# One small DVE step placed later, and matrix work spread differently between two sorts

## The diff under test

It has three parts.

1. The table of expert chunks. Ahead of exchange 0 there are 13 in place of 14. The single chunks behind exchanges 1, 3, 5, 7, 9 and 11 are gone. Behind exchange 13 there are 11 in place of 8. Behind 15, 17, 19 and 21 there is one each as before, and new are one each behind 23 and 25 and two behind 27. The sum is 32 in both.
2. `over_experts` may now cross the border between the two image pairs (chunk 16): it makes one loop for each pair, where it made one in all. Of the 11 chunks behind exchange 13, the first stands alone, two are a loop of one turn and eight are a loop of four.
3. The place of the mending row is worked out in a function `place_fix`, called behind `edge_scans(0, 1)`.

```diff
-EXPERT_CHUNKS = {-1: 14, 1: 1, 3: 1, 5: 1, 7: 1, 9: 1, 11: 1, 13: 8, 15: 1, 17: 1, 19: 1, 21: 1}
+EXPERT_CHUNKS = {-1: 13, 13: 11, 15: 1, 17: 1, 19: 1, 21: 1, 23: 1, 25: 1, 27: 2}
@@ over_experts
-            if lo < hi:
-                assert first // CHUNKS == (hi - 1) // CHUNKS
-                with engine.Fori(lo // 2, hi // 2) as g2:
-                    for u in (0, 1):
-                        step(2 * g2 + u, u, g2, first // CHUNKS)
+            for q in range(PAIRS):
+                a, b = max(lo, q * CHUNKS), min(hi, (q + 1) * CHUNKS)
+                if a < b:
+                    with engine.Fori(a // 2, b // 2) as g2:
+                        for u in (0, 1):
+                            step(2 * g2 + u, u, g2, q)
@@ vector engine
+            def place_fix():
+                dve.memset(fixs[:, :], 0.0)
+                dve.wait_ge(end_found, 16)
+                dve.tensor_scalar(e_(3), endf[:, :], 1.0, None, ALU.subtract)
...
+                dve.tensor_scalar(edge_i[:, 7:8], e_(7), SKIP, None, ALU.add).then_inc(fix_placed, 1)
+                flush()
...
-            dve.memset(fixs[:, :], 0.0)
-            dve.wait_ge(end_found, 16)
-            dve.tensor_scalar(e_(3), endf[:, :], 1.0, None, ALU.subtract)
...
                     edge_scans(k, u)
+                    if (k, u) == (0, 1):
+                        place_fix()
```

More of the change, by code:

```diff
@@ L1671, in heads @@
                 return v.rearrange("p t (h e) -> p t h e", e=EXPERTS)
+            def place_fix():
+                dve.memset(fixs[:, :], 0.0)
+                dve.wait_ge(end_found, 16)
+                dve.tensor_scalar(e_(3), endf[:, :], 1.0, None, ALU.subtract)
+                dve.tensor_tensor(e_(4), e_(0), e_(2), ALU.is_equal)
+                dve.tensor_scalar(e_(5), e_(0), float(M), None, ALU.is_lt)
+                dve.tensor_scalar(e_(6), partf[:, :], 1.0, c_(4), ALU.add, ALU.mult)
+                dve.tensor_scalar(e_(7), partf[:, :], c_(5), None, ALU.mult)
+                flush()
+                dve.tensor_tensor(e_(4), e_(4), e_(5), ALU.mult)
+                dve.tensor_tensor(e_(6), e_(3), e_(6), ALU.is_lt)
+                dve.scalar_tensor_tensor(out=e_(7), in0=e_(3), scalar=-SKIP, in1=e_(7), op0=ALU.add, op1=ALU.add)
+                flush()
+                dve.tensor_tensor(e_(4), e_(4), e_(6), ALU.mult)
+                flush()
+                dve.tensor_tensor(e_(7), e_(7), e_(4), ALU.mult)
+                flush()
+                dve.tensor_scalar(edge_i[:, 7:8], e_(7), SKIP, None, ALU.add).then_inc(fix_placed, 1)
+                flush()
             def own_terms():
```

## What the kernel has to compute

```python
e = leaky_relu(a_src[src] + a_dst[dst], 0.2)
e_max = segment_max(e, dst); ee = exp(e - e_max[dst])
alpha = ee / (segment_sum(ee, dst)[dst] + 1e-16)
agg = segment_sum(h[src] * alpha[:, :, None], dst)     # per token
scores = layernorm(agg + b_gat).mean over heads        # 4 per token
topk_s, topk_i = top_k(scores, 2); w = softmax(topk_s)
for ei in range(4):
    g = where(topk_i == ei, w, 0).sum(-1)
    out += g * (gelu(t @ W1[ei] + b1[ei]) @ W2[ei] + b2[ei])
x = t + out
```

## The kernel as it stood

| what | us |
|---|---|
| median of 3 runs (lowest, highest) | 3124.36 (3124.16, 3129.34) |
| profiled execution, its own time | 3121.95 |
| its span | 3120.2 |
| DVE busy | 1894.8 (61%) |
| POOL busy | 1338.0 (43%) |
| PE busy | 1012.3 (32%) |
| ACT busy | 688.0 (22%) |

### Profiler output for the unedited kernel

How to read it: one execution, slowest core, us unless ns; L and a number is a source line. 1 busy time by engine, 2 the same in 40 slices (tenths; PEclk the granted TensorE clock), 3 DMA queues, 4 the chain that set the end, 5 groups by cost and what they waited for, 6 DMA issues and landing times.

```text
span 3120.2 us, 21657 instructions
## 1 busy us (share of the span) xinstructions
PE 1012.3 (32%) x4867; PEld 680.5 (22%) x4867; DVE 1894.8 (61%) x3889; ACT 688.0 (22%) x1494; POOL 1338.0 (43%) x1344
## 2 busy tenths in 40 slices
PE   6777774999765007900741000000000000000000
PEld 3455442666544004600430000000000000000000
DVE  5999999997899771099995566111611111003788
ACT  3555552444333003300320000000000000000344
POOL 0000000000000027777047777777776777773750
PEclk9767775999877558955775555555555555555555
DMA  2222329822100101211111112112141221112567
GB/s 56 69 70 74 78 71 363 223 78 74 48 34 21 29 21 56 76 18 9 35 48 32 22 19 23 22 19 23 27 42 18 30 31 8 22 18 82 167 200 229
DMA packets 233361, 201.33 MB, mean 65 GB/s; under 512 B 76687, under 2 KB 181421, under 8 KB 232766
## 3 DMA queue, kind: packets, MB, share of 16 engines
q1 hardware_dynamic: 160112, 113.12, 13.3%
q0 software_dynamic: 49856, 44.80, 8.4%
q10 hardware_dynamic: 23314, 42.60, 3.9%
HBM read 93.52 MB, written 106.87 MB: 64 GB/s over the span
## 4 chain that ended last, share of the span: by engine, by line
POOL 34%; DVE 21%; issue 14%; PE 12%; DVEq 12%; DMA 4%; ACT 2%; SPq 0%; ACTq 0%; POOLq 0%
POOL sb_rows_g L695 29%; DVE sb_xi L1554 5%; DVE sb_xi L1561 4%; DVEq L1570 4%; POOL scr_adst_at_starts L699 4%; PE bank L924 4%; PE bank L914 3%; DVE sb_inv L1258 2%; DVEq L1289 2%; PE bank L840 2%; DVEq L1279 2%; DMA out_x<-sb_y_new 1%; PE bank L903 1%; DVE sb_stats L1231 1%; DVEq L1600 1%
## 5 line engine op out<-in xcount | busy, mean ns | idle before, releaser
L695 POOL DMA_INDIRECT sb_rows_g<-scr_node,sb_srcs x1024 | 1029.9, 1006 | 414.9 <-issue 311.7
L1561 DVE TENSOR_TENSOR sb_xi<-sb_xi 128x512 f32<-128x512 f32 (+2 forms) x852 | 429.1, 570 | 35.8 <-ACT sb_xi L1073 20.3
L1809 DVE TENSOR_TENSOR sb_score<-sb_rows_g,sb_df 128x256 f32<-128x256 f32 x16 | 7.0, 434 | 676.7 <-DMA sb_rows_g<-scr_node,sb_srcs 676.4
L903 PE MATMUL bank<-sb_ident,sb_xi 128*128 128x128 f32 x448 | 100.1, 412 | 532.9 <-DVE sb_xi L1555 327.9
L914 PE MATMUL bank<-sb_tnT_in,sb_w 128*128 128x512 f32 x512 | 246.2, 635 | 63.8 <-DVE sb_sinks L1657 37.7
L695 POOL DMA_INDIRECT sb_hid_y<-scr_level,sb_row_at x8 | 8.0, 995 | 597.9 <-DVE sb_row_at L1317 595.7
L924 PE MATMUL bank<-sb_w,sb_hid_y 128*128 128x128 f32 x2048 | 262.6, 282 | 0.0
L1554 DVE TENSOR_TENSOR sb_xi<-sb_xi 128x1024 f32<-128x1024 f32 (+2 forms) x258 | 243.5, 944 | 25.4 <-ACT sb_xi L1078 8.8
L1555 DVE TENSOR_TENSOR sb_xi<-sb_xi 128x1024 f32<-128x1024 f32 (+2 forms) x258 | 244.8, 949 | 0.0
L924 PEld LDWEIGHTS bank<-sb_w,sb_hid_y 128*128 128x128 f32 x2048 | 238.2, 192 | 29.0 <-issue 29.0
L1111 ACT ACTIVATE sb_ex<-sb_ex 128x512 f32<-128x512 f32 x16 | 10.1, 629 | 968.9 <-DVE sb_ex L1822 968.9
(11 more groups left out here) (334 smaller groups left out, 1660.1 us busy)
## 6 DMA issues: line engine op xcount, KB each, us to landing
scr_expert_out<-sb_y_new ACTq DMA_DIRECT2D x64, 512.0 KB, 3.7
sb_y_in<-scr_expert_out SPq DMA_DIRECT2D x32, 1024.0 KB, 6.7
scr_state<-sb_zeros POOLq DMA_DIRECT2D x6, 4096.0 KB, 55.8
sb_rows_g<-scr_node,sb_srcs POOLq DMA_INDIRECT x1024, 2.4
scr_state<-sb_state SPq DMA_DIRECT2D x16, 768.0 KB, 3.5
scr_tnT<-sb_tnT SPq DMA_DIRECT2D x34, 256.0 KB, 2.0
sb_tnT_in<-scr_tnT ACTq DMA_DIRECT2D x34, 256.0 KB, 2.7
sb_xa<-in_x SPq DMA_DIRECT2D x64, 128.0 KB, 2.6
```

The lines of the kernel that those rows point to most:

```text
L695: pool.indirect_dma_start(to, None, table, bass.IndirectOffsetOnAxis(ap=index, axis=0), **kw).then_inc(s, 16)
L903: last = pe.transpose(bank[b][:, m * P:(m + 1) * P], src[:, (4 * b + m) * P:(4 * b + m + 1) * P], ident[:, :])
L1561: last = dve.tensor_tensor(vb[:, :, d, :, c], va[:, :, d, :, 0], va[:, :, d, :, 1], ALU.min if c == d else ALU.max)
```

## Measured

Run time went down by 3.3%.

The changed kernel took 3023.36 us (median of 4 runs, 3019.45 to 3036.1) against 3126.85 us beside it (4 runs): 0.967 of the time, 95% interval 0.964 to 0.971. 3009 was forecast. It is faster by 103 us where the terms add up to 115. The profiled execution is the longest of the four, 3036.1 us, with a span of 3034.4. Two executions of kernels further down, one of the place alone and one of the scans with pauses, took 5073.78 and 5014.28 us (in the one that has a profile, PE is busy for 3303.6 us against 1038.3 here) and are left out of the medians and ratios.

The account below looks back on a forecast made before the run. POOL held 34% of the chain of waits, with DVE waiting 139.2 us for `endf` and POOL 103.1 us for `sb_reset`. 3121.95 - 17.0 - 97.7 = 3007.2, so 3009 expected; own range 3001 to 3020, wider range 3000 to 3026.

Parts of the forecast that it names:

- Exchange 0: Term 1: without the 14th chunk ahead of exchange 0, PE is free earlier and DVE waits less there, -17.0 us.
- The six chunks at no cost: Between the first exchanges: removing the six single chunks was costed at nothing, since they were hidden.
- The wait for `endf`: Ahead of the second sort: DVE's wait goes, only a 1.64 us register load stays, the sort begins 141 us earlier.
- The 11 chunks: Behind exchange 13: chunks of 17.14 us make DVE wait 43 us at exchange 14, its first compare coming 97.7 us earlier.
- POOL's wait of 5.4 us: Ahead of half (1, 0): POOL's wait for sources falls from 103.1 to about 5.4 us, half (0, 1) ending as before.
- the second term: From `endf` to the sources of half (1, 0): DVE is earlier and POOL gains the same, -97.7 us.
- The rival of held scatters: Beside the second sort: each scatter waits for a DVE instruction, half (0, 1) ends 63 us later, time 3067; chance 0.04.
- The chunks behind 23, 25 and 27: Late in the edge loop: the four chunks put there stay hidden, in the tightest half with 20 us to spare.
- The median: Whole kernel: 3007.2 us for the profiled execution, 3009 expected as median, since the earlier median lay 2.4 us above.
- a rival that did not happen: At exchange 0: the second term counts but the 17 us there do not, time 3026; chance 0.04.

Follow-up runs that it names:

- the place alone: The kernel before with only the mending row moved behind `edge_scans(0, 1)`, its chunk table kept: 3051.12 us, ratio 0.976.
- the scans with pauses: The kernel with 12 chunks ahead, plus DVE drains between the four groups of five scans in each half of the edge loop: 2982.18 us, ratio 0.952.
- 14 chunks: The changed kernel with 14 chunks behind exchange 13 in place of 11 and none behind 25 and 27: 3067.0 us, ratio 0.980.
- the merges with pauses: The kernel with 12 chunks ahead, plus a DVE drain between min and max in the second list's merges: 3025.55 us, one run.
- 12 chunks ahead: The changed kernel with 12 chunks ahead of exchange 0 in place of 13 and two behind exchange 23: 3018.58 us, ratio 0.966.

## Afterwards

### Why the prediction was right, and where not

- **Exchange 0.** 17.0 forecast, 17.8 measured, and 17.7 between the runs with the place moved.
- **The six chunks at no cost.** Exchange 0 to the first scatter took 367.2 us before and 367.6 after. Right.
- **The wait for `endf`.** Gone. Only the register load stays (0.71 us), and DVE's next wait is exchange 14.
- **The 11 chunks.** 17.14 us each forecast, 17.06 measured; wait 43 us forecast, 45.04 measured. Counted from the first scatter, DVE's sources of (1, 0) come 440.5 us later before and 343.4 after: 97.1 us earlier, where 97.7 were forecast. With 14 chunks the wait grew by 49.8 us, some three chunks, and turned into time, so the reasoning holds beyond the size forecast.
- **POOL's wait of 5.4 us.** This is the step that failed: there is none, and POOL is the last by 3.9 us. The step under it, that scatters beside the sort lose nothing, rested on windows with 128x512 compares; the merge of 128x1024 passes that ends the sort was not in them. From the first scatter to the first gather POOL took 6.9 us more (170.1 to 177.0), half (0, 1) 4.0 more (83.1 to 87.1) and half (0, 0) 1.6 less. Start of (1, 0) came 93.5 us earlier in place of 97.7. Of the 4.0 us in half (0, 1), 2.4 are the gather of 3.33 beside the scans of half (0, 0); before, POOL was waiting while these ran. To the end of the last gather the second term is 94.7 us; 17.8 + 94.7 are the 112.7 of the rest within 0.2.
- **The rival of held scatters** thus named a real mechanism and had its price nine times too high: 6.9 us, not 63. The rule cited there ("SBUF — State Buffer" in the Trainium skill, section "SBUF: two separate sides": the port pair is held for an instruction's whole length) agrees with this trace beside the compares: of the seven scatters of more than 1.1 us, six end 0.86 us behind the end of one compare, and the seventh (1.44 us) stands beside another instruction of DVE. It does not explain the gather beside the scans, held over the ends of ten. What failed in the price is that each scatter would wait for a whole compare: beside those of 128x512 they came in step with the ends and lost next to nothing. And the sentence on the gathers, that those beside the sort lose nothing, went by counts in 50 us; they cannot show the gathers of 1.4 to 3.3 us that stand in the same trace further on.
- **The chunks behind 23, 25 and 27.** Hidden: halves (1, 1) to (2, 1) of POOL's loop took 86.2, 84.8 and 84.7 us after and 86.3, 84.8 and 84.9 before.
- **The median**, 14 us above the forecast. 2 us are POOL's. The rest is put down to the start of the sort, and this is argued: the forecast took over the 520.5 us of one execution, but executions of one kernel spread over 20 us and more, and only those with a profile show their start. Whether the change also moves the mean of that start by some us is not settled: the medians differ by 103 to 106 us, the rests, each kernel read twice, by 107 to 115. The prediction's own range for its forecast ended at 3020; 3023.36 lies beyond it. It is inside the wider range only because that went up to 3026 for a rival that did not happen, and that part is luck.

### What to carry to other kernels

When a stall goes, ask who is last next on both sides of the handover, and count what the freed engine will now do beside the other one; here the engine that gained 97 us handed on 93. A loss priced "none" from one form of instruction holds for that form alone: look in the trace for the forms that will actually stand beside it, and at single instructions, since counts and means hide a few long ones. And where one stage's time varies by itself, compare kernels from a mark behind that stage.

### What was not expected of the hardware

- POOL's indirect DMAs are held by DVE's work, in two ways. Beside compares of 128x1024 a scatter ends 0.86 us behind the end of the compare that runs, 1.98 us in place of 0.98 at worst. Beside scans that begin every 0.24 us without a pause one gather takes 3.33 us in place of 0.94, in 15 of 16 halves, until 0.77 us behind the last scan. Three drains in each half, 0.65 us of DVE time, gave back 29.2 us of the rest. This had stood in the profile before, unseen, since a group's mean of 1006 ns hides it.
- Which gathers meet which DVE instructions moves their mean from kernel to kernel: 1013 to 1016 ns in two kernels where DVE does not wait at exchange 14, 1006 to 1007 in the changed kernel and with 12 chunks ahead, which is 6 to 9 us over 1024 gathers. That waiting as such is better is not shown: the kernel before has no such wait at 1003 to 1006 ns, and the merges with pauses have one at 1014.
- The involution's granted clock differed between executions of one kernel (0.64 in both windows, or 0.71 and 0.80), and the start of the first sort differed beside it, by up to 23.2 us.
